# Winograd convolution: operands laid out as planes of equal row position, with the tile index innermost

**Profile.** How to read it: one execution, slowest core, us unless ns; L and a number is a source line. 1 busy time by engine, 2 the same in 40 slices (tenths; PEclk the granted TensorE clock), 3 DMA queues, 4 the chain that set the end, 5 groups by cost and what they waited for, 6 DMA issues and landing times.

```text
span 894.0 us, 11639 instructions
## 1 busy us (share of the span) xinstructions
PE 820.3 (92%) x4755; PEld 464.2 (52%) x4755; DVE 767.1 (86%) x790; ACT 546.5 (61%) x604; POOL 62.9 (7%) x82
## 2 busy tenths in 40 slices
PE   3054999999999999999999999999999999999993
PEld 1022555555555555555555555555555555555551
DVE  4996999999999999999999999999999999997230
ACT  5676666667765666667665667667675657434221
POOL 2100000000000000000000000000000000000000
PEclk9576899999999999999999999999999999999997
DMA  7041467667776666767776666767767666544556
GB/s 321 0 145 70 115 158 198 199 200 215 187 206 192 191 162 185 200 198 212 201 195 194 196 166 179 198 194 210 216 181 201 196 163 173 134 121 132 145 130 158
DMA packets 23670, 157.26 MB, mean 176 GB/s; under 512 B 2752, under 2 KB 2752, under 8 KB 19520
## 3 DMA queue, kind: packets, MB, share of 16 engines
q0 software_dynamic: 9216, 51.38, 32.7%
q1 hardware_dynamic: 14400, 105.13, 30.7%
HBM read 105.12 MB, written 51.38 MB: 175 GB/s over the span
## 4 chain that ended last, share of the span: by engine, by line
PE 89%; DVE 6%; issue 2%; ACT 1%; DMA 1%; POOLq 0%; POOL 0%; SPq 0%; ACTq 0%; DVEq 0%
PE PS L719 88%; PE PS L696 1%; DMA Z<-w 1%; DVE D L529 1%; DVE D L565 1%; DVE Y L464 1%; DVE U L550 0%; ACT unread L311 0%; DVE U L573 0%; DVE U L577 0%; DVE filt L461 0%; DVE U L555 0%; DVE Z L455 0%; DVE Z L583 0%; DVE Y L471 0%
## 5 line engine op out<-in xcount | busy, mean ns | idle before, releaser
L719 PE MATMUL PS<-Z,filt 128*128 128x392 f16 x4608 | 804.0, 335 | 29.4 <-DVE Z L583 14.5
L719 PEld LDWEIGHTS PS<-Z,filt 128*128 128x128 f16 x4608 | 445.8, 97 | 379.1 <-issue 24.3
L368 ACT ACTIVATE Y<-PS,bias,alpha 128x784 f32<-128x784 f32 x64 | 64.2, 1004 | 193.8 <-PE PS L719 193.8
L583 DVE SCALAR_TENSOR_TENSOR Z<-U,scale,Z 128x2352 f16<-128x2352 f32 x64 | 168.6, 2662 | 1.1 <-ACT Z L349 1.1
L349 ACT ACTIVATE Z<-U,scale 128x2352 f16<-128x2352 f32 x64 | 140.8, 2247 | 12.1 <-DVE U L577 8.7
L529 DVE TENSOR_TENSOR D<-xT 128x3136 f32<-128x3136 f32 (+1 forms) x34 | 109.7, 3227 | 8.3 <-ACT xT L331 8.2
L356 ACT ACTIVATE M<-PS 128x784 f32<-128x784 f32 x64 | 52.3, 817 | 102.7 <-PE PS L719 102.7
L263 POOL DMA_DIRECT2D Y<-x x64 | 55.4, 865 | 803.3 <-ACT Y L368 791.1
L311 ACT ACTIVATE unread<-xT,neg_mean 128x1568 f32<-128x1568 f32 x64 | 102.2, 1597 | 3.1
L293 ACT ACTIVATE xT<-xT 128x3136 f32<-128x3136 f32 x32 | 89.9, 2809 | 0.0
L618 DVE TENSOR_TENSOR PS<-PS_sum 128x392 f32<-128x392 f32 x64 | 36.8, 575 | 61.0 <-ACT Y L368 59.7
(11 more groups left out here) (73 smaller groups left out, 190.5 us busy)
## 6 DMA issues: line engine op xcount, KB each, us to landing
xT<-x SPq DMA_DIRECT2D x32, 1568.0 KB, 7.6
Y<-x POOLq DMA_DIRECT2D x64, 784.0 KB, 7.0
out<-Y SPq DMA_DIRECT2D x64, 784.0 KB, 3.4
Z<-w SPq DMA_DIRECT2D x3, 768.0 KB, 5.8
bias<-b SPq DMA_DIRECT2D x1, 1.0 KB, 16.5
```

The lines of the kernel that those rows point to most:

```text
L368: act.activation(Y[:, k % YSLOTS, :, 0:TILE:TILE - 1, :].rearrange("p t r c -> p r t c"), PS[:, B_Y0:B_Y3 + 1, 0:NPOS].rearrange("p r (t c ...
L583: dve.scalar_tensor_tensor(Z[:, slot, 1, h, :, :, 1:COLS + 1], u_tiles(u, j), scale[:, u // 2 % 2, h:h + 1], Z[:, slot, 0, h, :, :, 1:COLS ...
L719: ins = pe.matmul(PS[:, bank, 0:NPOS], filt[:, i, kw, half, c * P:(c + 1) * P], Z[:, slot, part, half, :, PLACE[i], kw:kw + COLS], start=f ...
```

**Old kernel.**

| What | Value |
|---|---|
| Median of three runs | 892.48 us (892.04 to 893.46) |
| Profiled execution, its span | 895.79 us, span 894.0 us |
| PE busy | 820.3 us (92%), 4755 matmuls |
| DVE, ACT, POOL busy | 767.1, 546.5, 62.9 us |
| Chain that ended last | PE 89%, DVE 6%, issue 2% |
| 200 to 400 us: PE, DVE, ACT busy | 200.00, 185.37, 133.33 us, granted clock 1.00 |
| 40 to 80 us: PE, DVE, ACT busy | 20.00, 31.60, 23.62 us, granted clock 0.71 |

**Computes.**

```python
w_q = alpha * ternary(W)                      # W is (3, 3, 256, 256), values -1, 0, 1 times alpha
g = x.reshape(16, 56, 56, 32, 8)
m = mean(g, axis=(1, 2, 4)); s = var(g, axis=(1, 2, 4))
v = ((g - m) / sqrt(s + 1e-5)).reshape(x.shape)
y = conv(v, w_q, strides=(1, 1), padding='SAME')
out = x + relu(y + b)
```

**Change tried.** The host hands x over (and takes the output) as two halves of columns, in each four planes by the row's place r in its tile, in each plane the columns, and innermost the 14 tiles. A job is now 28 columns of all 14 tiles, again 392 positions. A column shift is an offset of 14 elements in `Z`, so that a matmul's moving operand is one run of 392 float16. Differences between rows of one tile are differences of planes (`row_differences`, `row_pairs`); those that reach into the next tile are `tile_differences`, with runs of 13 elements, and `edges` fills the tile at the border of the image from the group's mean. High and low parts are written for four inner and two outer products of a whole unit, instead of for all six of half a unit. `Z` has two slots of an image instead of four of half an image. The first image's order of work (`first_image`, `tile_first`) is written anew.

```diff
-        Z = sb("Z", [P, ZSLOTS, 2, HALVES, JT, PRODUCTS, PCOLS], F16)
+        Z = sb("Z", [P, ZSLOTS, 2, HALVES, PRODUCTS, PCOLS * TILES], F16)
...
-                                            Z[:, slot, part, half, :, PLACE[i], kw:kw + COLS],
+                                            Z[:, slot, part, half, PLACE[i],
+                                              first + kw * TILES:first + kw * TILES + NPOS],
...
-                dve.tensor_tensor(D2[:, d_at:d_at + rows].rearrange("p r c -> p (r c)"),
-                                  src[:, first + 2:first + 2 + rows].rearrange("p r c -> p (r c)"),
-                                  src[:, first:first + rows].rearrange("p r c -> p (r c)"),
-                                  ALU.subtract).then_inc(d2_made, 1)
...
+            def row_differences(u, fc):
...
+                dve.tensor_tensor(fc, X[:, slot, :, 2:4], X[:, slot, :, 0:2], ALU.subtract).then_inc(fc_made, 1)
...
+            def row_pairs(u):
+                slot = u % XSLOTS
+                dve.scalar_tensor_tensor(GB[:, :, :, :], X[:, slot, :, 0:2], -4.0, X[:, slot, :, 2:4],
+                                         ALU.mult, ALU.add).then_inc(ba_made, 1)
...
+            def tile_differences(u):
...
+                for j in range(2):
+                    rows = X[:, slot, j].rearrange("p r (c t) -> p r c t", t=TILES)
+                    ins = dve.tensor_tensor(across(GB, j), rows[:, 0:2, :, 1:TILES], rows[:, 2:4, :, 0:TILES - 1],
+                                            ALU.subtract)
+                ins.then_inc(g_made, 1)
...
+            def product0(fc, place):
+                return dve.scalar_tensor_tensor(u_row(place), g_plane(1), -4.0, plane(fc, 1), ALU.mult, ALU.add)
+
+            def product5(fc, place):
+                return dve.scalar_tensor_tensor(u_row(place), plane(fc, 0), -4.0, g_plane(0), ALU.mult, ALU.add)
...
+            def low(u, places, from_places, done):
+                h, slot = u % HALVES, u // 2 % ZSLOTS
+                dve.scalar_tensor_tensor(z_rows(slot, 1, h, places), U[:, from_places],
+                                         scale[:, u // 2 % 2, h:h + 1], z_rows(slot, 0, h, places),
+                                         ALU.mult, ALU.subtract).then_inc(done, 1)
...
+            def edges(u):
+                h, slot = u % HALVES, u % XSLOTS
+                act.wait_ge(mean_made, u // 2 + 1)
+                act.wait_ge(u_in_made, inner_turn(u - 1))
+                act.activation(edge(GB, 1, 0), x_edge(slot, 1, 0), ACT.Identity, bias=neg_group[:, h:h + 1])
+                act.activation(edge(GB, 0, TILES - 1), x_edge(slot, 2, TILES - 1), ACT.Identity,
+                               bias=mean[:, h:h + 1], scale=-1.0).then_inc(edges_made, 1)
...
             for u in range(2, UNITS + 1):
...
+                    dve.wait_ge(u_in_made, inner_turn(u - 1))
+                    tile_differences(u)
+                    row_differences(u, FC[:, :, :, :])
...
+                    low_inner(u - 1)
...
+                    low_outer(u - 1)
...
                     serve(2 * u - 5)
...
+                    product0(FC, PLACE[0])
+                    product5(FC, PLACE[5]).then_inc(u_out_made, 1)
...
+                    product3(FC, PLACE[3])
+                    dve.wait_ge(u_out_made, u + 1)
+                    row_pairs(u)
...
+                    product4(FC, PLACE[4])
+                    dve.wait_ge(ba_made, u + 1)
+                    product1(u, PLACE[1])
+                    product2(PLACE[2]).then_inc(u_in_made, 1)
```

More of the change, by code:

```diff
@@ L27 @@
 TILES = ROWS // TILE
-JT = TILES // 2
-NPOS = JT * COLS
+JCOLS = COLS // 2
+NPOS = JCOLS * TILES
 PIECE = PIXELS // 2
@@ L36 @@
 BLOCKS = JOBS * HALVES
-XSLOTS, ZSLOTS, YSLOTS = 3, 4, 3
-PLACE = (0, 2, 3, 4, 5, 1)
+XSLOTS, ZSLOTS, YSLOTS = 3, 2, 3
+PLACE = (4, 1, 2, 0, 3, 5)
+INNER = slice(0, 4)
+OUTER = slice(4, 6)
 B_M31, B_Y0, B_Y3, B_M2A, B_M4, B_M2B, B_STATS = 0, 2, 3, 4, 5, 6, 7
@@ L56, in sem @@
             return ctx.enter_context(nc.semaphore(name))
-        xT = sb("xT", [P, XSLOTS, ROWS + 2, COLS])
-        D2 = sb("D2", [P, ROWS + 1, COLS])
-        U = sb("U", [P, TILES, PRODUCTS, COLS])
-        Z = sb("Z", [P, ZSLOTS, 2, HALVES, JT, PRODUCTS, PCOLS], F16)
+        X = sb("X", [P, XSLOTS, 2, TILE, NPOS])
+        FC = sb("FC", [P, 2, 2, NPOS])
+        GB = sb("GB", [P, 2, 2, NPOS])
+        U = sb("U", [P, PRODUCTS, 2 * NPOS])
+        Z = sb("Z", [P, ZSLOTS, 2, HALVES, PRODUCTS, PCOLS * TILES], F16)
         filt = sb("filt", [P, PRODUCTS, KW, HALVES, CH], F16)
@@ L77, in build @@
         mean = sb("mean", [P, HALVES])
+        neg_group = sb("neg_group", [P, HALVES])
         mean6 = sb("mean6", [P, 2, HALVES])
@@ L92, in build @@
         alpha = sb("alpha", [P, 1])
[L95 to L101, removed]
+        z_home = Z[:, 1].rearrange("p a h r e -> p (a h r e)")
+        w_raw = z_home[:, 0:2 * w_len].bitcast(F32).rearrange("p (k n) -> p k n", k=KH)
+        w_abs = z_home[:, 2 * w_len:4 * w_len].bitcast(F32).rearrange("p (k n) -> p k n", k=KH)
+        y_home = Y[:, :, :, :].rearrange("p s r e -> p (s r e)").bitcast(F16)
         w_ter = y_home[:, 0:w_len].rearrange("p (k n) -> p k n", k=KH)
@@ L105, in build @@
         w_mix = y_home[:, w_len + 2 * w_row:w_len + 3 * w_row]
+        w_mark = U[:, :, :].rearrange("p r e -> p (r e)").bitcast(F16)[:, 0:w_len]
+        FC0 = Y[:, YSLOTS - 1].rearrange("p (j q) e -> p j q e", q=2)
         flat = [filt[:, i].rearrange("p b h c -> p (b h c)") for i in range(PRODUCTS)]
@@ L140, in build @@
         scale_made = sem("scale_made")
[L141 to L146, removed]
+        g_made = sem("g_made")
+        fc_made = sem("fc_made")
+        edges_made = sem("edges_made")
+        ba_made = sem("ba_made")
+        u_out_made = sem("u_out_made")
+        u_in_made = sem("u_in_made")
+        hi_in_made = sem("hi_in_made")
+        hi_out_made = sem("hi_out_made")
+        lo_in_made = sem("lo_in_made")
+        lo_out_made = sem("lo_out_made")
         m31_done = sem("m31_done")
@@ L159, in build, with inner_turn @@
         block = ctx.enter_context(nc.Block())
[L163 to L183, removed]
+        def inner_turn(u):
+            return u + 3
         def m2_bank(k):
@@ L190, in place3, with place_of, z_rows, edge @@
             return 1 - k % 2
-        def rows_of(k):
+        def place_of(k):
             image, j, c = k // 4, k // 2 % 2, k % 2
-            return c, image, slice(j * PIECE, (j + 1) * PIECE)
+            return c, image, j
+        FIRST_INNER = ((0, slice(0, 2), slice(0, 2)), (0, slice(2, 4), slice(4, 6)),
+                       (1, slice(0, 2), slice(2, 4)), (1, slice(2, 4), slice(0, 2)))
+        FIRST_OUTER = ((0, slice(2, 4)), (1, slice(4, 6)))
+        def z_rows(slot, part, half, places):
+            return Z[:, slot, part, half, places, TILES:TILES + 2 * NPOS]
+        def edge(tile, q, t):
+            return tile[:, q].rearrange("p j (c t) -> p j c t", t=TILES)[:, :, :, t]
+        def x_edge(slot, r, t):
+            return X[:, slot, :, r].rearrange("p j (c t) -> p j c t", t=TILES)[:, :, :, t]
+        def across(tile, j):
+            first = tile[:, 0, j, 0:1]
+            return bass.AP(tensor=first.tensor, offset=first.offset,
+                           ap=[first.ap[0], [2 * NPOS + 1, 2], [TILES, JCOLS], [1, TILES - 1]])
         @block.sync
@@ L200, in load @@
                 if unit >= XSLOTS:
-                    sp.wait_ge(e_made, unit - XSLOTS + 3)
-                sp.dma_start(xT[:, slot, 1:ROWS + 1, :].rearrange("p r c -> p (r c)"),
-                             x[unit % HALVES, :, unit // HALVES, :]).then_inc(x_loaded[slot], 16)
+                    gone = unit - XSLOTS
+                    sp.wait_ge(u_out_made if gone < HALVES else ba_made, gone + 1)
+                sp.dma_start(X[:, slot].rearrange("p j r e -> p (j r e)"),
+                             x[unit % HALVES, :, unit // HALVES].rearrange("p j e -> p (j e)")
+                             ).then_inc(x_loaded[slot], 16)
             def store(k):
-                c, image, rows = rows_of(k)
+                c, image, j = place_of(k)
                 slot = k % YSLOTS
                 sp.wait_ge(added[slot], 16 * (k // YSLOTS + 1))
-                sp.dma_start(out[c, :, image, rows],
-                             Y[:, slot].rearrange("p t r c -> p (t r c)")).then_inc(stored[slot], 16)
+                sp.dma_start(out[c, :, image, j],
+                             Y[:, slot].rearrange("p r e -> p (r e)")).then_inc(stored[slot], 16)
             for k in range(KH):
@@ L252, in _ @@
                 if slot == 1:
-                    pool.wait_ge(marks_summed, 1)
-                if slot == 2:
                     pool.wait_ge(excess_made, 1)
                     pool.wait_ge(ter_made, KH)
-                pool.memset(Z[:, slot, :, :, :, :, 0:PCOLS:PCOLS - 1].rearrange("p a h t r c -> p (a h t r) c"),
```

(227 more changed lines are left out.)

66 lines of the change are left out of this document (11 added, 55 removed).

**Forecast.** The prediction took TensorE to bound the kernel from about 89 us on. Its sum was 892.5 - 25 (matmuls) + 1 (collisions) = 868 us, with a range of 861 to 893 us.

**Outcome.** New time over old: 0.9707, so faster.

The changed kernel takes 866.68 us (866.52 to 866.84, 4 runs); the kernel before, run beside it, 892.97 us. The ratio is 0.9707, with a 95% interval of 0.969 to 0.9723: 26.3 us or 2.9% faster. The profiled execution took 866.80 us, its span is 865.0 us. That of the kernel before took 895.79 us, 2.8 us above its median, so the difference of the two spans, 29.0 us, is larger than that of the medians.

What follows compares the result with a forecast made beforehand.

Steps and rivals of the forecast that it cites:

- 5.5 of 8.2 lost ns: TensorE's matmul stream: one run of 784 bytes gives back 5.5 ns per matmul, 25 us over about 4,520 matmuls.
- the starts of runs: Matmul's moving operand, 7 runs of 56 elements: most of the 8.2 ns lost per matmul lies where runs start.
- The one that it named in support: Profile row of single-run matmuls, 512 columns at 1.2 GHz: starts every 425 ns against 426.7 in theory, nothing lost.
- the change of weights: TensorE: the 8.2 ns belong to changing weights, TensorE gains nothing, VectorE exceeds 50.1 us per image; near 901 us; slower 0.16.
- the low parts: VectorE: two low parts of 2,352 elements become 3,136 and 1,568; longer runs should make them slightly cheaper.
- the tile differences: VectorE: the 3,136-element difference becomes 1,456 + 1,568; runs of 13 should make the tile differences slightly dearer.
- collisions: An allowance of 1 us over the whole kernel, added to the forecast time.
- The start-up: Before the first `serve`, awaited by TensorE at 88.7 us: same VectorE work, later edges on ScalarE; nothing either way.

**Why the prediction was right, and where its reason was not.**

**Right: what bounds the kernel and what that is worth.** The prediction said that from about 89 us on TensorE alone sets the time, and that the question is what one matmul takes. It forecast 5.5 of 8.2 lost ns given back in each of some 4,520 matmuls, 25 us. The distance of starts fell from 171.5 to 165.9 ns. The 4,428 matmuls between the first 156 and the last 24 took 25.2 us less, 5.7 ns each. An image took 48.5 us instead of 50.1, as forecast. The time is 866.68 us, 868 was forecast.

**The main cause, and the step that failed.** The prediction took the loss to lie at the starts of runs, so that one run instead of seven pays it once. The measurements showed another cause: TensorE lost time on the runs that begin off a multiple of 8 bytes, while seven or fourteen runs that begin at one cost at most 2.5 ns a matmul, mostly nothing. Before, the six products lay side by side in rows of 58 float16 (116 bytes), and a column shift moved the read by 2 bytes. Two thirds of the matmuls began their seven runs off 8 bytes and took 172.9 to 176.3 ns. The third that began at 8 bytes took 165.5 ns, with the same seven runs. With nothing but each of the seven runs moved down to a multiple of 8 bytes, the old kernel took 867.53 us (ratio 0.969, 0.9674 to 0.9706), as fast as the changed one within the intervals (0.969 to 0.9723). Fourteen runs at such addresses in the new layout took 866.07 us, and the same fourteen one element further on 919.74 us. So the change gains because its single run has at most one beginning that is off, and one such beginning costs almost nothing. In the changed kernel a third of the matmuls begin at 4 modulo 8 and take 166.0 ns, the others 165.8. With one run in the old kernel, where a column shift is 14 bytes, those that begin at an odd element take 166.1 to 166.2 ns. That the column shift is now 28 bytes is therefore not what gains.

The size was right by luck. The prediction gave no row for 5.5 of the 8.2 ns. The one that it named in support cannot tell: nine matmuls of 512 columns in a single run, at 1.2 GHz, started every 425 ns, so that a single run seemed to lose nothing. At that clock no operand seen here lost anything. At a granted clock of 0.50 the seven runs of the kernel before and fourteen runs that begin one element off both started every 326.7 ns, which is 392 columns at 1.2 GHz; at 1.00 they lose 8.2 and 14.2 ns a matmul.

**Not shown in full: how much a run pays.** It is (176.3 - 165.5)/7 = 1.5 ns at 2 bytes off and 1.1 ns at 4 bytes off where the runs lie 696 bytes apart, 0.9 ns at 2 bytes off where they lie 116 bytes apart, and 0.84 ns with fourteen runs of 28. Seven runs 128 bytes apart cost 2.5 ns in all where the first begins at 8 modulo 16 and nothing at 0; seven runs 116 bytes apart, three of them at 4 modulo 8, cost nothing. Every run here is a multiple of 8 bytes long, so that one that begins off 8 bytes also ends off, and the two are not told apart. Several rules fit, and none was singled out.

The Trainium skill's page "SBUF — State Buffer" (section "Door 1: The DMA port swizzle") has lines of 16 bytes, with a penalty for each access that crosses to a new one. The count of such lines does not decide the time here: 14 runs touch 56 of them where one run touches 49 or 50, and both take 165.8 to 165.9 ns. The same skill's "TensorE: Matmul & The Clock Gate" (section "Wait — 56ns, not 53.3ns?") gives N/2.4 GHz plus about 2.5 ns between starts at the higher clock, N being the columns. For 392 columns the estimate by that page is 165.8 ns, and the trace agrees with 165.9.

**The rival that fell: the change of weights.** It held that the 8.2 ns belong to loading other weights for each matmul. The weights are loaded as before in every kernel here, and 5.7 ns went. What is left over 163.3 ns is 2.5 ns in the changed kernel and in the old one with its runs moved down; whether that belongs to the weights was not tried.

**VectorE: the sum was about right, the parts were not.** The prediction had the low parts slightly cheaper with longer runs and the tile differences slightly dearer, and allowed 1 us for collisions. The low parts of a unit took 5,321 ns against 5,324, so the longer runs gave nothing. Over the whole kernel VectorE was busy 765.6 us instead of 767.1. The differences took 3,605 against 3,418 ns. From 200 to 800 us VectorE was busy 570.95 us instead of 556.17, in a stretch in which TensorE did 3,662 matmuls instead of 3,545, and TensorE never waited. No collision is to be seen there.

**The start-up: forecast as nothing, and it gave something, how much is open.** In the profiled runs the stream began at 86.21 instead of 88.72 us. But the profiled execution of the kernel before was 2.8 us above that kernel's median, and part of these 2.5 us may be that execution's own. The old kernel with one run and with its reads moved down began the stream at 87.30 and 87.42 us; five traces of the new layout have it at 85.57 to 86.21 us, also where a matmul takes 177.5 ns. So some 1 to 2 us come with the new layout and its order of work and not with the speed of a matmul. The chain passes over the group mean of the second image, which TensorE does behind its first blocks. The last 36 matmuls ahead of it took 73.96 - 65.00 = 8.96 us before, at a granted clock of 0.70 from 60 to 70 us; 7.67 us with the aligned reads (clock 0.83); 5.98 us in the changed kernel (clock 0.88). Which part of that is due to the earlier first products was not tried alone.

**What to carry to other kernels.**

When TensorE is the bound, take the distance of matmul starts from the timeline and hold it against columns / 2.4 GHz; here it was 171.5 against 163.3 ns, and the 5.7 ns of it that could be had back were 3% of the kernel. Do this at the higher clock, as at 1.2 GHz the loss did not show. Sort those distances by what the operand's address does before blaming the shape: seven or fourteen runs of a moving operand that began at multiples of 8 bytes cost nothing or at most 2.5 ns a matmul, and with the runs one element off it was 6 to 12 ns. A convolution must shift by one position, so that its reads cannot simply be moved down to 8 bytes. There lay a dimension under the shift, as the tiles here, so that the operand stays one run.

**What the runs showed of the hardware that was not expected.**

- A moving operand of 14 runs of 28 float16 is read as fast as one of 392: 165.8 ns against 165.9, kernels of 866.07 and 866.68 us.
- The same 14 runs 2 bytes further on: 177.5 ns, a kernel of 919.74 us. At a granted clock of 0.50 they take 326.7 ns, no more than 392 columns at 1.2 GHz.
- 7 runs of 56, 696 bytes apart, by their offset modulo 8: 165.5 ns at 0, 172.9 at 4, 176.3 at 2, 176.1 at 6.
- One run that begins at an odd element: 166.1 to 166.2 ns, almost nothing lost; one run at any offset met here: 165.0 to 167.1 ns.
